# Rows chosen expert by expert, three bits a round, inside a gated cross-attention and mixture-of-experts block

**Profile.** How to read it: one execution, slowest core, us unless ns; L and a number is a source line. 1 busy time by engine, 2 the same in 40 slices (tenths; PEclk the granted TensorE clock), 3 DMA queues, 4 the chain that set the end, 5 groups by cost and what they waited for, 6 DMA issues and landing times.

```text
span 1444.6 us, 34285 instructions
## 1 busy us (share of the span) xinstructions
PE 1279.6 (89%) x12501; PEld 965.9 (67%) x12501; DVE 938.0 (65%) x1605; ACT 710.2 (49%) x1162; POOL 483.8 (33%) x581
## 2 busy tenths in 40 slices
PE   3899999999999999962129999999999999999995
PEld 2455655555566656532017898888988888898884
DVE  1677877777877777626866666575756657574441
ACT  2477777777777777642004333243333334343331
POOL 5134344444444444221011334333333333233222
PEclk9999999999999999985558999999999999999998
DMA  3234554555545444344201324232332313312112
GB/s 109 75 102 137 139 141 137 139 130 141 140 138 141 140 141 127 104 141 100 88 10 51 92 41 114 37 89 60 64 91 60 98 30 89 64 31 42 31 24 22
DMA packets 157546, 131.77 MB, mean 91 GB/s; under 512 B 33792, under 2 KB 144256, under 8 KB 157440
## 3 DMA queue, kind: packets, MB, share of 16 engines
q1 hardware_dynamic: 140928, 108.20, 26.3%
q0 software_dynamic: 15360, 21.31, 9.0%
q10 hardware_dynamic: 1152, 0.79, 0.2%
HBM read 71.64 MB, written 28.97 MB: 70 GB/s over the span
## 4 chain that ended last, share of the span: by engine, by line
PE 46%; DVE 4%; DMA 1%; issue 1%; ACT 0%; POOL 0%; DVEq 0%; POOLq 0%; PEldq 0%
PE ps_g L1342 15%; PE ps_y L1356 15%; PE ps_u L1342 15%; DVE junk L1462 2%; PE ps_z L1326 1%; PE ps_i L1309 1%; DVE hot L1550 1%; DVE cand L1485 0%; DVE inc L1480 0%; DVE wl L1474 0%; DMA out_rows<-y,sidx 0%; PE ps_i L1276 0%; DMA wflat<-wsel 0%; DMA got<-rows,gidx 0%; DMA wall<-wflat 0%
## 5 line engine op out<-in xcount | busy, mean ns | idle before, releaser
L918 DVE TENSOR_REDUCE mx<-ps_s 128x4 f32<-128x1024 f32 x256 | 312.4, 1220 | 112.6 <-PE ps_s L554 112.4
L748 ACT ACTIVATE pT<-ps_k 128x1024 f32<-128x1024 f32 x256 | 260.3, 1017 | 76.7 <-PE ps_k L569 76.4
L1431 ACT ACTIVATE sg<-ps_g 128x512 f32<-128x512 f32 x160 | 95.6, 597 | 402.5 <-PE ps_u L1342 402.5
L1619 DVE SCALAR_TENSOR_TENSOR hs<-ps_u,sg 128x512 f32<-128x512 f32 x160 | 109.7, 689 | 261.2 <-ACT sg L1431 261.0
L1247 POOL DMA_INDIRECT out_rows<-y,sidx x80 | 134.5, 1681 | 420.5 <-DVE y L1605 253.6
L1342 PE MATMUL ps_g<-zh,wh 128*128 128x256 f16 x640 | 175.1, 274 | 4.7 <-issue 1.7
L1356 PE MATMUL ps_y<-wh,hh 128*128 128x256 f16 x640 | 175.3, 274 | 2.8 <-DVE hl L1596 2.8
L1356 PE MATMUL ps_y<-wl,hh 128*128 128x256 f16 x640 | 175.2, 274 | 0.0
L1356 PE MATMUL ps_y<-wh,hl 128*128 128x256 f16 x640 | 175.2, 274 | 0.0
L1342 PE MATMUL ps_g<-zh,wl 128*128 128x256 f16 x640 | 175.1, 274 | 0.0
L1342 PE MATMUL ps_g<-zl,wh 128*128 128x256 f16 x640 | 175.1, 274 | 0.0
(11 more groups left out here) (189 smaller groups left out, 2524.3 us busy)
## 6 DMA issues: line engine op xcount, KB each, us to landing
xt<-in_x SPq DMA_DIRECT2D x32, 256.0 KB, 4.1
cT<-in_ctx SPq DMA_DIRECT2D x32, 256.0 KB, 2.9
qa<-qh SPq DMA_DIRECT2D x128, 64.0 KB
ka<-kh SPq DMA_DIRECT2D x128, 64.0 KB, 2.6
xr<-in_x SPq DMA_DIRECT2D x32, 256.0 KB, 2.8
rb<-rinv SPq DMA_DIRECT2D x32, 256.0 KB
out_rows<-x SPq DMA_DIRECT2D x32, 256.0 KB, 2.3
rows<-zr SPq DMA_DIRECT2D x32, 256.0 KB, 2.5
```

The lines of the kernel that those rows point to most:

```text
L748: nc.scalar.activation(pT[:, t % NPT, :, :, :].rearrange("p a c q -> p (a c q)"), ps_k[:], ACT.Exp, scale=SM_SCALE / M_SCALE).then_inc(p_d ...
L918: nc.vector.tensor_reduce(mx[:, t // 4, :, :, t % 4].rearrange("p c a -> p a c"), ps_s[:].rearrange("p (a c k) -> p a c k", a=KC, c=TC), A ...
L1431: nc.scalar.activation(sg[m % 2][:], ps_g[m % 2][:].rearrange("p (c q) -> p c q", c=2), ACT.Silu, scale=1.0 / (Z_SCALE * W_SCALE)).then_in ...
L1619: nc.vector.scalar_tensor_tensor(out=hs[m % 2][:], in0=ps_u[m % 2][:].rearrange("p (c q) -> p c q", c=2), scalar=H_SCALE / (Z_SCALE * W_SC ...
```

**Old kernel.**

| what | value |
| --- | --- |
| time, median of 3 (lowest to highest) | 1447.15 us (1442.64 to 1447.84) |
| time of the profiled execution | 1446.38 us |
| its span | 1444.6 us |
| PE busy | 1279.6 us (89%) |
| DVE busy | 938.0 us (65%) |
| ACT busy | 710.2 us (49%) |
| GpSimd (POOL) busy | 483.8 us (33%) |

**Task.**

```python
def reference(x, ctx_1024, g_xattn, g_ffn, ...):            # x, ctx: (32, 256, 256)

    def _L0_ffn_ref(x, router_w, wg, wu, wd):               # wg, wu: (8, 256, 1024), wd: (8, 1024, 256)
        E = 8
        K = 2
        CF = 1.25
        B, L, D = x.shape
        xf = x.reshape(-1, D)
        N = xf.shape[0]
        capacity = max(1, int(CF * N / E))
        logits = xf @ router_w.T
        probs = jax.nn.softmax(logits, axis=-1)
        topw, topi = jax.lax.top_k(probs, K)
        topw = topw / (topw.sum(-1, keepdims=True) + 1e-06)
        fe = topi.reshape(-1)
        fw = topw.reshape(-1)
        ft = jnp.repeat(jnp.arange(N), K)
        order = jnp.lexsort((-fw, fe))
        se, sw, st = (fe[order], fw[order], ft[order])
        counts = jax.ops.segment_sum(jnp.ones_like(se), se, num_segments=E)
        starts = jnp.cumsum(counts) - counts
        rank = jnp.arange(N * K) - starts[se]
        keep = rank < capacity
        pos = jnp.where(keep, rank, capacity)
        disp = jnp.zeros((E, capacity + 1, D), x.dtype).at[se, pos].set(xf[st])
        disp = disp[:, :capacity]
        g = jnp.einsum('ecd,edf->ecf', disp, wg)
        u = jnp.einsum('ecd,edf->ecf', disp, wu)
        eo = jnp.einsum('ecf,efd->ecd', jax.nn.silu(g) * u, wd)
        gathered = eo[se, jnp.minimum(pos, capacity - 1)]
        contrib = gathered * (sw * keep.astype(x.dtype))[:, None]
        return jnp.zeros_like(xf).at[st].add(contrib).reshape(B, L, D)

    x = x + jnp.tanh(g_xattn[0]) * _L0_xattn_ref(_layernorm(x, axis=-1), ctx_1024, ctx_1024, ...)
    x = x + jnp.tanh(g_ffn[0]) * _L0_ffn_ref(_layernorm(x, axis=-1), L0_ffn_router_w, L0_ffn_wg, L0_ffn_wu, L0_ffn_wd)
    return x
```

**Change tried.** The search is done for one expert at a time, on wsel as it lies, without the trip through DRAM. A round compares the expert's 64 tiles with seven candidates at once and settles three bits, so that ten rounds do. Expert 0 is chosen before the first chunk, as are the first four steps of expert 1; the remaining steps of each later expert (18 in all: ten rounds, thresholds, ranks, places and one-hot columns, four one-hot groups, the list) are spread over the chunks of the expert before it, four to a chunk, with DVE's part in the stream of its hidden values and PE's small sums between its matmul groups. The one-hot matrices become 64 positions x 20 columns. Results are scaled on ACT (weigh), and low weights of the next expert are made on GpSimd by a subtraction, for which ACT makes a second pass over the raw weights to scale them in place.

```diff
-OH = 8
+LO = 64
+HI = CAP // LO
+OH = 16
 OHG = T // OH
-OHC = 3
+RADIX = 8
+ROUNDS = 10
+BITS = 3
+PICKS = RADIX - 1
+LEAD = 4
+TURNS = 4
...
+        def chosen(e, q):
+
+            return e + 2 if q == CHUNKS - 1 else e + 1
+
+        def turn_of(q, x):
+
+            return x if q == CHUNKS - 1 else LEAD + TURNS * q + x
...
-            wflat = dram["wflat"]
-            sp.dma_start(wflat.rearrange("(e p t) -> p e t", e=E, p=P), wsel[:]).then_inc(w_out, 16)
             sp.dma_start(g_raw[:], dram["g_ffn"].partition_broadcast(P)).then_inc(g_in, 16)
-            sp.wait_ge(w_out, 16)
-            sp.dma_start(wall[:], wflat.rearrange("(q n) -> q n", q=P)).then_inc(w_in, 16)
             sp.dma_start(weight_cols(dram["rows"], GROUPS[1]), wts[:, GROUPS[1][0]:GROUPS[1][1], :]).then_inc(wts_in, 16)
...
+            def split_low(e, ep, n):
+
+                pool.wait_ge(scaled, PREP * e + n - 2)
+                if n == 0 and due(e - 1):
+                    pool.wait_ge(y_mm, CHUNKS * (e - 1))
+                nc.gpsimd.tensor_tensor(wl[ep][:, weight_pieces(n)], raw[:, weight_pieces(n)], wh[ep][:, weight_pieces(n)],
+                                        ALU.subtract).then_inc(wl_done, 1)
+
...
+                    if q < PREP and later(e):
+                        split_low(e + 1, 1 - ep, q)
...
+            def sums(e, k):
+
+                pe.wait_ge(counted, ROUNDS * e + k + 1)
+                nc.tensor.matmul(ps_i[:, SUMS], ones[:], cnt[:], start=True, stop=True).then_inc(summed, 1)
+
+            def totals(e):
+
+                pe.wait_ge(both_done, 2 * e + 2)
+                nc.tensor.matmul(ps_i[:, TOT], both[:], ones[:, 0:1], start=True, stop=True)
+                nc.tensor.matmul(ps_i[:, GT], ones[:], n_gt[:], start=True, stop=True).then_inc(tot_mm, 1)
+
+            def ranks(e):
+
+                pe.wait_ge(bef_done, 2 * e + 2)
+                nc.tensor.matmul(ps_i[:, P:2 * P], tri[:], both[:], start=True, stop=False)
+                nc.tensor.matmul(ps_i[:, P:2 * P], ones[:], before[:], start=False, stop=True).then_inc(rank_mm, 1)
...
-                    if bank_free:
-                        pe.wait_ge(list_step, 3 * e - 2)
                 pe.wait_ge(hot_done, OHG * e + g + 1)
+                a = LISTS.start + g * HI
                 for k in range(OH):
-                    t = g * OH + k
-                    last = nc.tensor.matmul(ps_i[:, 0:2 * SLOTS], hot[g % 2][:, k, :], rhs[ep][:, t, :],
-                                            start=(t == 0), stop=(t == T - 1))
+                    last = nc.tensor.matmul(ps_i[0:LO, a:a + HI], hot[g % 2][:, k, :], rhs[:, g * OH + k, :],
+                                            start=(k == 0), stop=(k == OH - 1))
...
+                    def help_now(x):
+
+                        if later(to - 1):
+                            help_select(to, turn_of(q, x))
+
...
                     up(nn, par, ep, 0)
+                    if q and later(e):
+                        help_select(e + 1, turn_of(q - 1, TURNS - 1))
+                    elif not q and due(e) and later(e):
+                        help_select(e + 1, turn_of(CHUNKS - 1, TURNS - 1))
                     up(nn, par, ep, 1)
                     if q < CHUNKS - 1 or later(e):
                         slots_to_columns(nn + 1, 1 - par)
                     if due(nn):
-                        down(nn - 1, 1 - par, ep if q else 1 - ep)
-                    next_slots(e, ep, OHC * q)
+                        down(nn - 1, 1 - par, ep if q else 1 - ep, lambda: help_now(0))
+                    else:
+                        help_now(0)
+                    help_now(1)
                     up(nn, par, ep, 2)
-                    next_slots(e, ep, OHC * q + 1)
+                    help_now(2)
                     up(nn, par, ep, 3)
-                    next_slots(e, ep, OHC * q + 2)
 
             all_pairs(pe, pair)
             down(E * CHUNKS - 1, 1, 1)
...
                                      scale=W_SCALE).then_inc(wh_done, 1)
+                if due(e):
+                    nc.scalar.activation(raw[:, weight_pieces(n)], raw[:, weight_pieces(n)], ACT.Copy,
+                                         scale=W_SCALE).then_inc(scaled, 1)
+
+            def weigh(nn, par):
+
+                act.wait_ge(y_mm, nn + 1)
+                act.wait_ge(wsc_done, nn + 1)
+                if due(nn - 1):
+                    act.wait_ge(added, 32 * (nn - 1))
+                for c in range(CH):
+                    last = nc.scalar.activation(y[par][:, c, :], ps_y[par][:, c * D:(c + 1) * D], ACT.Copy,
+                                                scale=wsc[par][:, c, :])
...
+                        if m == 2 and due(nn):
+                            weigh(nn - 1, 1 - par)
                         if m == 2 and q < PREP and later(e):
...
-            def split_low(e, ep, n):
-
-                dve.wait_ge(wh_done, PREP * e + n + 1)
-                cols = weight_pieces(n)
-                nc.vector.scalar_tensor_tensor(out=wl[ep][:, cols], in0=raw[:, cols], scalar=W_SCALE, in1=wh[ep][:, cols],
-                                               op0=ALU.mult, op1=ALU.subtract).then_inc(wl_done, 1)
...
+            def count(e, k):
+
+                if k == 0:
+                    dve.wait_ge(w_set, e + 1)
+                    dve.wait_ge(cand_set, 1)
+                else:
+                    dve.wait_ge(cand_set, (ROUNDS - 1) * e + k + 1)
+                nc.vector.tensor_tensor(mask[:], w_e[:].unsqueeze(1).to_broadcast([P, PICKS, T]),
+                                        picks(k).bitcast(F32).unsqueeze(2).to_broadcast([P, PICKS, T]),
+                                        ALU.is_ge).then_inc(masked, 1)
+                dve.wait_ge(masked, ROUNDS * e + k + 1)
+                with nc.allow_low_precision(reason="counts of 64 are exact in half precision"):
+                    nc.vector.tensor_reduce(cnt[:], mask[:], AX_X, ALU.add).then_inc(counted, 1)
+
+            def refine(e, k):
+
+                now, nxt = best[k % 2], best[(k + 1) % 2]
+                dve.wait_ge(summed, ROUNDS * e + k + 1)
+                nc.vector.scalar_tensor_tensor(out=now[:, 1:], in0=ps_i[:, SUMS], scalar=float(CAP),
+                                               in1=picks(k).bitcast(F32), op0=ALU.is_ge, op1=ALU.mult).then_inc(picked, 1)
+                dve.wait_ge(picked, ROUNDS * e + k + 1)
+                nc.vector.tensor_reduce(nxt[:, 0:1], now[:, 0 if k else 1:], AX_X, ALU.max).then_inc(low_set, 1)
+                if k + 1 < ROUNDS:
+                    dve.wait_ge(low_set, ROUNDS * e + k + 1)
+                    nc.vector.scalar_tensor_tensor(out=cand[:], in0=steps[:], scalar=BITS * (ROUNDS - 2 - k),
+                                                   in1=nxt[:, 0:1].bitcast(I32).to_broadcast([P, PICKS]),
+                                                   op0=ALU.logical_shift_left, op1=ALU.bitwise_or).then_inc(cand_set, 1)
+
+            thr = best[ROUNDS % 2][:, 0:1]
...
+            def above(e):
+
+                dve.wait_ge(low_set, ROUNDS * (e + 1))
+                nc.vector.tensor_scalar(both[:, 0:T], w_e[:], thr, None, ALU.is_gt, ALU.add,
+                                        accum_out=n_gt[:]).then_inc(both_done, 1)
+                nc.vector.tensor_scalar(both[:, T:], w_e[:], thr, None, ALU.is_equal).then_inc(both_done, 1)
+
+            def tiles_before(e):
+
+                dve.wait_ge(tot_mm, e + 1)
+                nc.vector.tensor_tensor(before[:], tmask[:], ps_i[:, TOT].to_broadcast([P, P]), ALU.mult).then_inc(bef_done, 1)
+                nc.vector.tensor_scalar(need[:], ps_i[:, GT], -1.0, float(CAP), ALU.mult, ALU.add).then_inc(bef_done, 1)
+
+            def places(e):
+
+                dve.wait_ge(rank_mm, e + 1)
+                dve.wait_ge(bef_done, 2 * e + 2)
+                nc.vector.tensor_scalar(eq_in[:], ps_i[:, RANK_EQ], need[:, 0:1], None, ALU.min).then_inc(place, 1)
+                nc.vector.scalar_tensor_tensor(out=keq[:], in0=ps_i[:, RANK_EQ], scalar=need[:, 0:1], in1=both[:, T:],
+                                               op0=ALU.is_lt, op1=ALU.mult).then_inc(place, 1)
+                dve.wait_ge(place, 7 * e + 1)
+                nc.vector.tensor_tensor(pos_i[:], eq_in[:], ps_i[:, RANK_GT], ALU.add).then_inc(place, 1)
+                dve.wait_ge(place, 7 * e + 2)
+                nc.vector.tensor_tensor(kept[:], both[:, 0:T], keq[:], ALU.add).then_inc(place, 1)
+                dve.wait_ge(place, 7 * e + 3)
+                nc.vector.tensor_scalar(tile_i[:], pos_i[:], 6, None, ALU.arith_shift_right).then_inc(place, 1)
+                dve.wait_ge(place, 7 * e + 5)
+                nc.vector.scalar_tensor_tensor(out=je_x[:], in0=kept[:], scalar=-KEPT, in1=tile_i[:], op0=ALU.mult,
+                                               op1=ALU.add).then_inc(place, 1)
```

(203 more changed lines are left out.)

166 lines of the change are left out of this document (27 added, 139 removed).

**Effect.** Run time went up by 6.7%.

The kernel took 1544.18 us (median; 1542.04 to 1544.62) against 1444.93 us before on the same chip: a ratio of 1.067, 95% interval 1.0645 to 1.0695. It is 99 us slower. The profiled execution took 1544.44 us, with a span of 1542.7.

A forecast was written before the change was run, and what follows sets the result against it. Ahead of the first chunk the DVE, PE and DMA chain was taken as the bound, in the chunks PE. With 34 us saved and 26 given back, 8 are won: 1439 us, range 1416 to 1463.

The forecast's parts named there:

- the sum over the chunks: In the chunks: ACT's work 13, late places and one-hot groups 8, small sums 5, together 26 us given back.
- The way to the first chunk: From the router's weights to the first up group: 51 us instead of 85.2, so 34 saved.
- ACT's load: In the chunks: scaling and second pass make sg about 2.5 us late, all but 0.6 hidden, in 21 chunks: 13.
- Late places and one-hot groups, and PE's small sums: In the chunks: places, columns and first one-hot group hold PE 1.2 us per expert, seven times: 8; small sums 5.
- The strongest way to a loss: In most chunks DVE's longer stream holds PE by a further 0.7 us, making 1463 us; chance of slower 0.26.

**Why the prediction was wrong.**

The forecast was 1439 us, 8 won; the kernel took 1544, 99 lost. The failed step is the sum over the chunks: it counted DVE's, ACT's and PE's new work and gave GpSimd's subtraction no price at all. That subtraction cost 102 us.

**Main cause: GpSimd's subtraction stops DVE.** GpSimd makes the low weights in 21 instructions of 4.6 us. Each of the 21 times, one DVE instruction that reads two SBUF operands stood until the subtraction ended: a sum of 64 columns took 4.6 us instead of 0.24, the setting of 7 candidates 4.7 instead of 0.17, the 1024-column one-hot 6.1 instead of 1.2, one of two held low parts of the hidden values (hl) 5.4 instead of 0.7. With the subtraction cut to 64 of 2048 columns, and ACT and DVE doing all their work, the kernel took 1442.5 us instead of 1544.2: 102 us, more than the whole loss. DVE's busy time fell by 91.8, which is 4.4 for each of 21. With GpSimd writing for 5.2 us without reading, the two-operand instructions kept their times, which leaves the subtraction's reading as what holds them.

This agrees with the Trainium skill, "SBUF — State Buffer", section "Who interferes with whom": a DVE instruction with two SBUF inputs contends with a GpSimd instruction that reads SBUF, and not with one that only writes. The same section says that DVE's tensor_scalar can enter two-port modes and contends with GpSimd in them. That agrees with the write-only run, where a 64-column tensor_scalar between SBUF tiles took 4.9 us on average in its seven places; no run here shows in which mode it ran.

**How a held DVE becomes PE time.** The chain of waits of the changed kernel at one place (start us, us, what):

```profile
891.71 0.70 DVE hs L1679
...
894.30 6.13 DVE hot L1567
900.43 0.04 issue
900.48 0.67 PE ps_i L1299 x16
901.15 4.39 PE ps_y L1359 x24
```

PE's small sums and one-hot products for the next expert stand inside the down group. When the one-hot columns come late, PE stands in the middle of a down group whose operands are ready. The windows around it (span; PE, PEld, DVE, ACT, POOL busy us; granted clock; DMA) show the second price:

```profile
898.00:900.48 2.48, 0.05 (x2) 0.00 (x1) 2.48 (x2) 0.00 (x0) 1.33 (x1) 1.00 0.00 0
900.48:901.80 1.32, 1.32 (x23) 1.23 (x24) 1.29 (x3) 0.00 (x0) 0.00 (x0) 1.00 0.92 134
901.80:905.20 3.40, 3.40 (x19) 2.42 (x17) 1.73 (x7) 0.00 (x0) 1.01 (x1) 0.50 0.73 256
905.20:908.00 2.80, 2.80 (x27) 2.50 (x26) 0.00 (x0) 0.00 (x0) 0.98 (x1) 1.00 0.34 97
```

After PE had stood idle for 2.4 us the granted clock fell from 1.00 to 0.50, that is from 2.4 to 1.2 GHz, at 901.8 us, when PE was busy again, and was back at 1.00 at 905.2. Over the whole kernel PE was busy 1324.5 us for the same 12560 matmuls that took 1289.8 without the long subtraction: about 35 of the 102 us are slower matmuls. The rest is waiting. In the chunks of the two profiled executions, with the whole subtraction and with 64 columns of it, PE waited 72.3 and 9.3 us for DVE's one-hot columns and counts and was busy 714.9 and 680.6: 63.0 and 34.3 us, together 97.3 of the 98.8 by which the chunks differ.

**The way to the first chunk was right.** The forecast was 51 us instead of 85.2, 34 saved: ten rounds of three bits for one expert instead of 30 of one bit for all, no DRAM trip, and half as many one-hot groups. The profile shows 48.0, 37 saved, and its parts fit: the rounds with the weight quarters took 24.6 us against 25 forecast, the steps from the thresholds to the list 13.3 against 15, the first steps of expert 1 10.2 against 11.

**ACT's load was right in part.** It was put at 13 us: the second pass of 1.8 us and the scaling of results come before sg, the activated gate values, and PE's double buffering hides all but about 0.6 of the delay in each of 21 chunks. Without the second pass a kernel with the short subtraction took 1425.5 us instead of 1442.5: 17, for the second pass alone. PE waited for sg in 13 places, 8.8 us in all, and 6.3 us for one-hot columns that DVE made late; without the second pass both waits are gone. So the path through sg carried about half, and that the sum is near is partly luck. How far the delay reaches depends on what DVE does behind a late sg: with DVE making the low weights there, the second pass cost 35 us (1478.4 against 1443.5). The scaling of results by itself was not tried.

**Late places and one-hot groups, and PE's small sums, came near in sum but not one by one.** They were put at 8 and 5 us. In the run with neither the long subtraction nor the second pass, the chunks took 702.0 us, 17.9 more than before (684.1), where the forecast has 13. But PE has no wait for one-hot columns on its list there, and it was busy 677.9 us against 663.4, 14.5 more, with 94 small matmuls more and a granted clock of 0.98 against 0.99. So most of the 17.9 is longer PE work, where the small sums were put at 5, and late columns cost PE no wait there; with the second pass kept they cost 6.3 us in seven places, where the forecast has 8. How the 14.5 divides between the sums and the clock was not measured.

**The strongest way to a loss named the wrong reason.** It was that DVE's longer stream holds PE by 0.7 us in most chunks, for 1463 us. PE does wait for DVE, but for a DVE that stands. With GpSimd's part short, the whole longer stream stays and the kernel ends at 1442.5. A DVE that works longer has a price too, a smaller one: with the low weights made on DVE in one pass, as before the change, the kernel took 1443.5 us, 18 more than with neither those nor ACT's second pass (1425.5), which is the time of the kernel before (ratio 0.9989, 0.9974 to 1.0003).

The account of the profiled executions: 37.2 saved ahead of the chunks (85.2 less 48.0), 1.6 later start of the stage, 98.8 for GpSimd's subtraction (817.8 less 719.0 in the chunks), 17.0 for the second pass (719.0 less 702.0), 17.9 for the rest: together 98 lost, which is the difference of the spans. It comes out because each term is the step from one measured kernel to the next; another order of the steps would divide it otherwise.

**What to carry to other kernels.**

Before work is moved to GpSimd because it has time, ask which DVE instructions will run beside it: those with two SBUF operands stood here for its whole length when it read SBUF, and 4.6 us of GpSimd work cost about 4.4 of DVE however small the DVE instruction was. In a profile the sign is a DVE instruction whose mean lies far above that of its size and which ends with a GpSimd one, or its own usual time behind it (the one-hot, by 1.1 us); it counts as busy time, so no wait is shown for it. Put such work on GpSimd only where DVE has slack of its length, or where DVE's instructions beside it take one input from PSUM. And count what the freed time is spent on: the 37 us won ahead of the chunks were given back inside them even with the split done as before, 720.1 us against 684.1.

**What the runs showed of the hardware.**

Cutting the GpSimd instruction in four did not free DVE: at 20 of 21 places four back-to-back subtractions of 512 columns held one DVE instruction, at one of them for 5.09 us, as one of 2048 did for 4.68. An instruction that had begun shortly ahead of the subtraction was held as well: the one-hot at 894.30 us, 0.40 ahead of GpSimd's at 894.70, took 6.13 us. A GpSimd instruction that only fills a tile left two-operand instructions alone (kept 182 ns) but held a 64-column tensor_scalar for 4.9 us. DVE's instructions with one operand in PSUM were not held beside a subtraction: the sum that gives the positions (pos_i) took 0.21 us in all seven places, and the one product for the hidden values (hs) that ran beside one stayed within the 676 to 693 ns of all 160.
